# A perceiver block on one core: three blocks with barriers made one, with the work at their seams reordered

**Profiler page.** The page is one execution under the profiler, slowest core; times in us unless marked ns, Lnnn a source line. Parts: engine busy times, 40 slices in busy tenths (PEclk is TensorE's granted clock), DMA queues, the critical chain, the costliest instruction groups (busy, mean ns, idle before and its releaser), DMA issues. The chain is left out here.

```text
span 842.8 us, 12634 instructions
## 1 busy us (share of the span) xinstructions
PE 719.5 (85%) x4738; PEld 579.0 (69%) x4746; DVE 550.9 (65%) x980; ACT 364.8 (43%) x804; POOL 368.0 (44%) x282
## 2 busy tenths in 40 slices
PE   0548769999999999998499897999999999999950
PEld 0437658778777787876377675788888788888730
DVE  7976877656555555546747678654435389757688
ACT  2554435656565656556445365412121333222141
POOL 6451746667777777322510003343434334535003
PEclk9979988999999999999589898899999999999955
DMA  9020000040000000000030001323232323220002
GB/s 343 1 100 26 26 1 26 27 176 26 26 26 28 26 26 27 1 2 1 1 150 0 1 1 65 116 79 110 80 108 80 108 75 106 85 72 1 1 0 100
DMA packets 11228, 47.48 MB, mean 56 GB/s; under 512 B 1888, under 2 KB 2208, under 8 KB 10656
## 3 DMA queue, kind: packets, MB, share of 16 engines
q1 hardware_dynamic: 11168, 46.68, 15.8%
HBM read 44.58 MB, written 2.10 MB: 55 GB/s over the span
## 5 line engine op out<-in xcount | busy, mean ns | idle before, releaser
L1166 POOL TENSOR_TENSOR parts<-raw,parts 128x1536 fp32r<-128x1536 f32 x32 | 114.1, 3566 | 173.3 <-ACT parts L1162 173.3
L149 PE MATMUL ps_kv<-parts 128*128 128x256 f32 (+1 forms) x376 | 131.3, 349 | 0.0
L150 PE MATMUL ps_kv<-parts 128*128 128x256 f32 (+1 forms) x376 | 124.4, 331 | 0.0
L151 PE MATMUL ps_kv<-parts 128*128 128x256 f32 (+1 forms) x376 | 122.8, 327 | 0.0
L149 PE MATMUL ps_qkv<-yT_h,parts 128*128 128x512 f32 x256 | 102.6, 401 | 2.6 <-PEq L1239 2.3
L150 PE MATMUL ps_qkv<-yT_l,parts 128*128 128x512 f32 x256 | 102.1, 399 | 0.0
L151 PE MATMUL ps_qkv<-yT_h,parts 128*128 128x512 f32 x256 | 101.9, 398 | 0.0
L853 DVE SCALAR_TENSOR_TENSOR k_l<-ps_kv,bk,k_h 128x256 fp32r<-128x256 f32 x62 | 30.0, 484 | 107.2 <-ACT k_h L703 107.0
L1654 ACT ACTIVATE xf<-ps_qkv 128x512 f32<-128x512 f32 x32 | 19.1, 596 | 155.1 <-PE ps_qkv L151 155.1
L796 ACT ACTIVATE probs<-ps_s,nmax 128x256 f32<-128x256 f32 x124 | 57.6, 471 | 62.8 <-DVE nmax L969 62.1
L1709 DVE TENSOR_TENSOR z<-ps_qkv,xf 128x512 f32<-128x512 f32 x32 | 22.1, 691 | 95.4 <-PE ps_qkv L151 92.9
(11 more groups left out here) (388 smaller groups left out, 1672.4 us busy)
## 6 DMA issues: line engine op xcount, KB each, us to landing
raw<-in_wffn SPq DMA_DIRECT2D x32, 768.0 KB, 4.2
c_raw<-in_ctxT SPq DMA_DIRECT2D x16, 512.0 KB, 3.4
raw<-in_wqkvT SPq DMA_DIRECT2D x1, 3072.0 KB, 11.6
raw<-in_wkvT SPq DMA_DIRECT2D x4, 512.0 KB, 8.3
out<-raw SPq DMA_DIRECT2D x8, 256.0 KB, 2.1
x_sb<-in_x SPq DMA_DIRECT2D x1, 1536.0 KB, 12.4
raw<-in_wq SPq DMA_DIRECT2D x1, 1024.0 KB, 6.5
raw<-in_wp SPq DMA_DIRECT2D x1, 1024.0 KB, 4.7
```

Source lines behind the costliest of these rows:

```text
L149: nc.tensor.matmul(out_ap, ll, rh, start=start, stop=False)
L150: nc.tensor.matmul(out_ap, lh, rl, start=False, stop=False)
L151: return nc.tensor.matmul(out_ap, lh, rh, start=False, stop=stop)
L1166: nc.gpsimd.tensor_tensor(f_l[:, n % NR], f_raw[:, n % NR], f32(f_h[:, n % NR]), ALU.subtract).then_inc(s_fl, 1)
```

**Starting point.**

| what | us |
|---|---|
| median of 3 runs | 839.55 |
| the profiled execution: its own time / its span | 844.63 / 842.8 |
| PE, PEld busy | 719.5 (85%), 579.0 |
| DVE, ACT, POOL busy | 550.9, 364.8, 368.0 |
| 50 to 60: PE, DVE busy; granted clock | 1.01, 8.76; 0.67 |
| 60 to 80: PE, DVE busy; granted clock | 17.52, 12.40; 0.82 |
| 80 to 120: PE, DVE busy; granted clock | 30.02, 30.95; 0.94 |
| 120 to 360: PE, DVE busy; granted clock | 231.46, 146.76; 0.98 |
| 400 to 410: PE, DVE busy; granted clock | 5.99, 8.25; 0.50 |
| 410 to 420: PE, DVE busy; granted clock | 4.13, 7.71; 0.67 |
| 420 to 430: PE, DVE busy; granted clock | 7.11, 6.63; 0.56 |
| 460 to 800: PE, DVE busy; granted clock | 327.32, 211.76; 0.97 |
| 800 to 843: PE, DVE busy; granted clock | 12.61, 36.61; 0.51 |

**Computes.**

```python
# x: (16, 64, 512), ctx: (16, 256, 512)
x = x + xattn(layernorm(x), ctx)   # q = qdq(x) @ qdq(wq).T + bq; k, v = split(ctx @ wkv.T + bkv); 16 heads
                                   # softmax(q k / sqrt(32)) v; qdq(o) @ qdq(wp).T + bp
x = x + attn(layernorm(x))         # q, k, v = split(rms(x) @ w_qkv.T); w = exp(rms(k))
                                   # y = sigmoid(rms(q)) * cumsum(w v) / (cumsum(w) + 1e-6)
                                   # u, g = split(y @ w_swiglu.T); x + (u * silu(g)) @ w_out.T
x = x + ffn(layernorm(x))          # each row picks one of 64 tiles of 8 columns by the signs of its norm,
                                   # and adds a piecewise linear spline of those columns
def _qdq(x):                       # int8 codes of a row
    s = maximum(max(abs(x), axis=-1) / 127, 1e-8)
    return clip(round(x / s), -127, 127) * s
```

**Change tried.** All three stages become functions per engine, called one after the other in one block. The buffers of the cumulation stage are laid out anew, so that hT_h and some small tiles lie apart from those that attention still uses. Two new waits on s_qd hold GpSimd back in the opening. On TensorE the first norm's turn is issued within attention, and the feed-forward stage's first products are reordered. The diff without changes of indentation, cut to its core:

```diff
-    WP_STEPS, WP_TURN, SPREAD = {4: (0, 3), 5: (3, 8), 6: (8, 13), 7: (13, 18), 8: (18, 23), 9: (23, 28)}, (6, 8, 9, 13), 5
+    WP_STEPS = {4: (0, 1), 5: (1, 4), 6: (4, 6), 7: (6, 9), 8: (9, 10), 9: (10, 13), 10: (13, 15), 11: (15, 17), 12: (17, 18), 13: (18, 20)}
+    NEAR_AT = (3, 4, 8, 11)
+    WP_TURN, SPREAD = (7, 9, 13, 14), 5
+    def w_near(o):
+        return wp_t[:] if o % 2 else o_b
...
     # attention, gpsimd
     split_ctx(1)
     pool.wait_ge(s_xcode, 2)
+    pool.wait_ge(s_qd, 4)
     quantise(1)
+    pool.wait_ge(s_qd, 8)
     for b in range(B):
...
-    for c in range(KC - 1):
-        pool.wait_ge(s_qwh, c + 1)
-        pool.tensor_tensor(qw_l[:, c], qw_raw[:, c], f32(qw_h[:, c]), ALU.subtract).then_inc(s_qwl, 1)
...
     # attention, tensor, in step u
-    if u == 0:
-        pe.wait_ge(s_klo, G)
-        spread(0, ps_pt[:].rearrange("p c i n -> p (c i n)"))
...
+    if u == 0:                      # behind project_k, project_v
+        pe.wait_ge(s_qt, 1)
+        spread(0, ps_m)
...
+    if u == U:
+        pe.wait_ge(s_exp, 2 * U - 2)
+        turn(0)
...
     # attention, scalar
+    def weights_high(c):
+        nc.scalar.activation(qw_h[:, c], qw_raw[:, c], ACT.Copy).then_inc(s_qwh, 1)
+    def near_output_weight(o):
+        act.wait_ge(s_wsc, 2)
+        if o >= 2:
+            act.wait_ge(s_code, KC + o - 1)
+        act_c.link(nc.scalar.activation(w_near(o), w_raw[:, o], ACT.Identity, bias=magic[:, 0:1],
+                                        scale=w_inv[:, 1, o:o + 1]))
+        nc.scalar.activation(w_near(o), w_near(o), ACT.Identity, bias=magic[:, 1:2]).then_inc(s_near, 1)
...
-    if b == B - 1:
-        if g == 0:
-            act.wait_ge(s_qw, 16)
-            act.wait_ge(s_kt, U)
-            act.wait_ge(s_vps, 2 * B)
-        nc.scalar.activation(qw_h[:, g], qw_raw[:, g], ACT.Copy).then_inc(s_qwh, 1)
...
+    if u in NEAR_AT:
+        near_output_weight(NEAR_AT.index(u))
+    if u == U - 1:
+        act.wait_ge(s_qw, 16)
+        act.wait_ge(s_kt, U)
+        act.wait_ge(s_vps, 2 * B)
+        weights_high(0)
+        weights_high(1)
+        norm(0)
     turned_weights(U)
+    weights_high(2)
+    weights_high(3)
+    norm(1)
...
     # attention, vector: opening
-    x_scale(1)
     query(0)
+    x_scale(1)
     v.wait_ge(s_x[1], 16)
-    for t in range(2, 5):
-        row_stats(t)
+    row_stats(2)
     queries_low(0)
-    v.wait_ge(s_dsgn, 1)
-    for n in range(KC):
-        diagonal(n, dsgn[:, n:n + 1])
...
     if u == 0:
         queries_low(1)
-        row_stats(5)
+        v.wait_ge(s_dsgn, 1)
+        for n in range(KC):
+            diagonal(n, dsgn[:, n:n + 1])
+        row_stats(3)
...
     # the other row statistics in steps 2 and 3, x_deviations(OTHERS) in step 4 (before: 3),
     # the diagonals of w_s in step 3 (before: 4); weight_codes(o) now of 5 parts, not 7:
+    src, near_o = w_raw[:, o], w_near(o)
+    def first():
+        v.wait_ge(s_near, KC + o + 1)
+        dve.link(v.scalar_tensor_tensor(src, near_o, f32(nh), src, ALU.mult, ALU.add))
...
-    if u == U:
-        v.wait_ge(s_qwh, KC)
-        v.tensor_tensor(qw_l[:, KC - 1], qw_raw[:, KC - 1], f32(qw_h[:, KC - 1]),
-        ALU.subtract).then_inc(s_qwl_last, 1)
+    if u in (U - 1, U):
+        for c in range(2 * (u - U + 1), 2 * (u - U + 1) + 2):
+            v.wait_ge(s_qwh, c + 1)
+            v.tensor_tensor(qw_l[:, c], qw_raw[:, c], f32(qw_h[:, c]), ALU.subtract).then_inc(s_qwl, 1)
...
     def chunk_low(n):
         nc.gpsimd.wait_ge(s_fh, n + 1)
-        nc.gpsimd.tensor_tensor(f_l[:, n % NR], f_raw[:, n % NR], f32(f_h[:, n % NR]), ALU.subtract).then_inc(s_fl, 1)
+        for w in ((slice(0, D), slice(D, 2 * D), slice(2 * D, WC)) if n < 3 else (slice(0, WC),)):
+            ins = nc.gpsimd.tensor_tensor(f_l[:, n % NR, w], f_raw[:, n % NR, w], f32(f_h[:, n % NR, w]), ALU.subtract)
+        ins.then_inc(s_fl, 1)
...
     # cumulation, vector: norm_roots(LATE) in t == 3 behind mixed(1), not ahead of weighted(2)
...
     # feed-forward, tensor
-    for i, (tgt, off, done, free) in enumerate(((ps_g, KC * P, s_g, s_gate), (ps_u, 0, s_u, s_hid))):
-        if n == 0 and i == 1:
-            cumulate(T - 1)
-            turn_y(T - 2)
-        if n == 1 and i == 1:
-            turn_y(T - 1)
+    for tgt, off, done, free in ((ps_g, KC * P, s_g, s_gate), (ps_u, 0, s_u, s_hid)):
+        if n == 0:
+            pe.wait_ge(s_wv, T - 1)
+            pe.wait_ge(s_we, 2 * T if off == 0 else 2)
+        if n == 1:
+            pe.wait_ge(s_wh, T)
+            pe.wait_ge(s_wv, T)
...
     up(0)
-    for n in range(AHEAD):
+    cumulate(T - 1)
+    turn_y(T - 2)
+    up(1)
+    turn_y(T - 1)
+    up(2)
+    down(0)
+    down(1)
+    for n in range(2, AHEAD):
         up(n + 1)
         down(n)
...
-    # three blocks, one for each stage
+    with nc.Block() as block:
+        @block.tensor
+        def _(pe):
+            attention_tensor(pe)
+            cumulation_tensor(pe)
+            feed_forward_tensor(pe)
...
```

More of the change, by code:

```diff
@@ new lines, in attention_tensor, with turn_weight, spread, turn_x @@
+    def attention_tensor(pe):
+        m_bf = ps_m[:].bitcast(BF16)
+        def turn_weight(n, dst):
+            pe.wait_ge(s_code, n + 1)
+            for c in range(KC):
+                ins = pe.transpose(dst[:, c * P:(c + 1) * P], w_code[:, n % 2, c * P:(c + 1) * P], identb[:])
+            ins.then_inc(s_tp, 1)
+        def spread(i, dst):
+            pe.wait_ge(s_diag, KC * (i + 1))
+            for c in range(KC):
+                ins = pe.matmul(dst[:, c * P:(c + 1) * P], ones[:], diag[:, c], start=True, stop=True)
+            ins.then_inc(s_bc, 1)
+        def turn_x(t):
+            pe.wait_ge(s_xcode, 2 * t + 2)
+            for c in range(KC):
+                pe.transpose(m_bf[:, c * P:(c + 1) * P], x_code[:, c * P:(c + 1) * P], identb[:])
+            pe.matmul(ps_m[:, 2 * P:3 * P], ones[:], x_diag[:], start=True, stop=True).then_inc(s_xt, 1)
+        def project_q(t, groups=range(G)):
+            pe.wait_ge(s_xqT, 2 * t + 2)
+            for g in groups:
+                if t == 0:
+                    pe.wait_ge(s_tpc, g + 1)
+                for c in range(KC):
+                    ins = pe.matmul(ps_m[:, g * P:(g + 1) * P], wqT[:, c, g * P:(g + 1) * P],
+                                    xqT[:, t % 2, c], start=(c == 0), stop=(c == KC - 1))
+            if G - 1 in groups:
+                ins.then_inc(s_qps, 1)
+        def project_k(b, g):
+            pe.wait_ge(s_csplit, b + 1)
+            if b == 0 and g >= 2:
+                pe.wait_ge(s_klo, g - 1)
+            elif b >= 1:
+                pe.wait_ge(s_klo, G * b + g)
+            for c in range(KC):
+                w = slice(g * P, (g + 1) * P)
+                ins = split3(key_bank(b, g), kw_h[:, c, w], kw_l[:, c, w], c_h[:, b % 2, c], c_l[:, b % 2, c],
+                             c == 0, c == KC - 1)
+            ins.then_inc(s_kt, 1)
+        def project_v(b, r, half):
+            if half == 0 and 2 * b + r:
+                pe.wait_ge(s_vsb, 2 * b + r)
+            w = slice(D, 2 * D)
+            m = slice(r * P, (r + 1) * P)
+            for c in range(2 * half, 2 * half + 2):
+                ins = split3(ps_v, c_h[:, b % 2, c, m], c_l[:, b % 2, c, m], kw_h[:, c, w], kw_l[:, c, w],
+                             c == 0, c == KC - 1)
+            if half:
+                ins.then_inc(s_vps, 1)
+        def scores(u):
+            b, g = u // G, u % G
+            pe.wait_ge(s_klo, u + 1)
+            pe.wait_ge(s_qd, 4 * (b + 1))
+            if u == LAST + 1:
+                pe.wait_ge(s_klo, U)
+                pe.wait_ge(s_vsb, 2 * B)
+            elif u > LAST + 1:
+                pe.wait_ge(s_exp, 2 * u - 2)
+            elif u >= 1:
+                pe.wait_ge(s_exp, 2 * u)
+            banks = score_banks(u)
+            for n, (q, k) in enumerate(((qd_l, k_h), (qd_h, k_l), (qd_h, k_h))):
+                for i in range(2):
+                    r = slice(64 * i, 64 * i + 64)
+                    ins = pe.matmul(banks[:, i], q[r, b % 2, g, i], k[r, b % 2, g], start=(n == 0), stop=(n == 2))
+            ins.then_inc(s_s, 1)
+        pe.wait_ge(s_ones, 2)
+        pe.wait_ge(s_const, 16)
+        def turn_q(n):
+            if n >= 2:
+                pe.wait_ge(s_tpc, n - 1)
+            turn_weight(n, ps_o[n % 2][:].bitcast(BF16)[:, 0:D])
+        turn_q(0)
+        pe.wait_ge(s_kwl, KC)
+        project_k(0, 0)
+        project_v(0, 0, 0)
+        turn_x(0)
+        project_k(0, 1)
+        project_v(0, 0, 1)
+        turn_q(1)
+        project_k(0, 2)
+        project_v(0, 1, 0)
+        turn_q(2)
+        project_q(0, range(0, 2))
+        project_k(0, 3)
+        project_v(0, 1, 1)
+        project_q(0, range(2, 3))
+        turn_q(3)
+        project_q(0, range(3, 4))
+        for u in range(U + 2):
+            b, g, t, step = u // G, u % G, u // 8, u % 8
+            if u <= LAST:
+                scores(u)
```

(258 more changed lines are left out.)

1855 lines of the change are left out of this document (772 added, 1083 removed).

**Effect.** The kernel now needs 2.3% less time.

The kernel after takes 822.58 us (median of 4 runs, 819.63 to 825.53) beside 839.75 us before (4 runs, 839.21 to 846.92). The ratio is 0.9765, with a 95% interval of 0.9735 to 0.9795: 2.35% or 19.7 us off. The profiled execution after took 822.77 us, its span is 821.0 us (before: 842.8, in an execution of 844.63 us, which is 4.9 above its kernel's median; so this pair of traces lies further apart than the medians).

The account below looks back on a forecast made before the run. The kernel was taken as bound, where the change acts, by hand-overs in front of TensorE, not its work. 5 + 5 + 6 + 2 = 18 us off 839.5 gave 821 us, 8 times in 10 between 809 and 831.

Parts of the forecast that it names:

- Opening: First scores' 9.1 us wait for qd_l: three VectorE steps moved away (some 3 us), GpSimd held back (about 2); 5 us off.
- Attention to cumulation: After the barrier TensorE waits 5.2 us for normed rows; norm and turn come earlier, VectorE gets three more subtractions; 5 us off.
- Cumulation to feed-forward: Two VectorE steps slowed beside GpSimd's chunks, now cut in three; up(0) covers VectorE's last tile; 6 us, clock 2 more.
- The steady stretches between them: Stretches between the idle windows 50 to 60, 400 to 430 and 518 to 540 us, said to be untouched, as the tail.
- The other side: ScalarE copies and VectorE subtractions delay attention's end beyond the barriers' cost, and VectorE loses the opening's gain: about 842 us.

**Why the prediction was right in its sum, and where one step failed.**

The main cause of the outcome: TensorE waits less at four hand-overs, in attention's opening, between attention and cumulation, between tiles 3 and 4 of the cumulation, and between cumulation and feed-forward. They give 7.0, 4.1, 6.1 and 6.3 us in the first pair of traces (the first is 3 to 5 by all runs), and the reasons differ. The largest single edit is one that the forecast gave nothing: moving the roots of the last two tiles' norms behind the steps that TensorE needs, in the middle of the cumulation stage, took 6.1 us off. On the kernel before alone it measured 0.9926 of its time, 6.2 us. Taking away the two barriers gives 4 to 5 us: with three blocks put back the kernel took 827.51 us, 3.9 us more by the ratios and 4.6 by the traces. The reordered opening gives 3 to 5 us, and the last layer's low parts on VectorE instead of GpSimd 3.5.

- **Opening, 5 us off.** The step said that three VectorE steps taken from in front of the first scores (some 3 us) and a held GpSimd (about 2 us) bring them forward. TensorE's wait for the queries' low parts fell from 9.1 to 6.2 us. The held GpSimd gave 2.4 of it (four parts take 1.76 us instead of 4.14) and the moved steps only 0.5. With the old opening put back the kernel took 825.67 us, 5.3 us more by the ratios, 2.7 by the traces. The size was right within the spread of this stretch; one of its two terms was not.
- **Attention to cumulation, 5 us off.** Measured 4.1. The size was about right and the split was not: I had put the gain on the barrier, the early norm and VectorE's blocked steps together, and booked its three further subtractions as a cost. With the three blocks back this seam loses only 0.9 us. With the subtractions back on GpSimd it loses 3.5 and stands within 0.6 of the kernel before: with ScalarE's copies as late as they now are, moving 5.3 us of work onto the busy engine was the gain. The Trainium skill, SBUF — State Buffer, "Who interferes with whom", has VectorE instructions with two SBUF inputs contend with GpSimd instructions that read SBUF, one waiting for the other to end. The traces agree: 3.90 and 3.13 us for steps of 0.75 and 0.69 whose inputs both lie in SBUF, and an unchanged 0.74 for one that has one of its inputs in PSUM. A step with a single input, in SBUF, was held up as well, 3.52 us for 0.43.
- **Cumulation to feed-forward, 6 us and 2 for the clock.** Measured 6.3 in all. The mechanisms were there: the granted clock of 0.83 and 0.67 before is 1.00 after. But the terms overlap. Undone one by one, the barrier costs 4.5 us, the cut of the chunks 1.9 and the order of TensorE's products 1.6, 8.0 together for 6.3. I had given the cut about 6 us of VectorE's time in full; it takes 4.4 off two steps and 1.9 off the end (and the second of the two steps named, a cast, needs 0.43 us when nothing holds it up, not 0.7). What the clock alone gave was not separated.
- **"The steady stretches between them … are not touched."** This is the step that failed. The diff moves norm_roots(LATE) within tile 3 of the cumulation stage; I listed it and gave it nothing. Before, VectorE stood 2.55 us for an estimate of ScalarE's in front of these small steps, TensorE waited 4.6 us behind them, and the stretch fell from 14.9 to 8.8 us. It is the largest term of any single edit.
- **The sum.** 18 us forecast, 19.7 measured by the ratio (17.2 by the medians). That it fits is luck: the missed 6.1 us stand against a first seam, a second seam and stretches elsewhere that gave about 1, 2 and 1.6 us less than counted, and an opening of about the size counted. With the terms at hand and the missed one added, I would have said 24.
- **The other side.** Two things were to make the kernel slow together. That ScalarE's four copies and VectorE's four subtractions at the end of attention delay the last softmax did not happen: the first seam takes 21.6 to 22.6 us in every kernel with that order, 25.8 before. That the opening's gain is lost again did happen in part, though later than the 60 to 120 us named: a lead of 4 to 7 us at the exponentials of step 8 is one of at most 1.5 at step 14 (about 113 to 153 us).

What stays open: which of the opening's moves carries it beyond the first scores (they were undone together) and what takes part of it back; what the early norm and turn at the first seam give, which were not undone by themselves; and why the last two stretches are 0.4 and 0.7 us longer in the kernel after. Of these, the 0.7 goes with the blocks (the end takes 59.5 us with three and 60.1 with one), and the 0.4 does not (188.1 us with either, 187.7 before).

**What to carry to other kernels.**

Read each engine's list for small steps that wait in front of large ones that another engine needs: a 1 us group of tiny steps behind a 2.55 us wait cost 6.1 us here, and moving it is one line. A barrier cost much where an engine could have begun whole products behind it, and little where its next input was late anyway (4.5 against 0.9 us). At a seam, work moved from GpSimd to a busier VectorE can still be a gain; price a GpSimd subtraction by the VectorE steps that lie beside it. And when two traces of the same code differ, find the step at which they part before giving the difference to the change.

**What the runs showed of the hardware.**

In the opening, before anything that the change touches, VectorE's steps of 0.16 us on two columns last up to 2.3 us each while GpSimd subtracts (9.25 us for four). The kernel before meets three of them and the kernel after two. The code is the same up to there; VectorE's first step, which waits for a transfer of x, starts at 5.07 us in the one and 4.90 in the other, and GpSimd at 10.44 and 10.45. Their timelines, before (three held up) and after (the last free step and the first held up):

```profile
10.46 2.34 DVE L946 TENSOR_TENSOR sd<-sd,rs 128x2 f32<-128x2 f32 x1
12.84 2.27 DVE L133 TENSOR_SCALAR x_nh<-sd 128x2 fp32r<-128x2 f32 x1
15.15 2.25 DVE L134 SCALAR_TENSOR_TENSOR x_nl<-sd,x_nh 128x2 f32<-128x2 f32 x1
```

```profile
10.30 0.16 DVE L962 TENSOR_TENSOR sd<-sd,rs 128x2 f32<-128x2 f32 x1
10.49 2.33 DVE L133 TENSOR_SCALAR x_nh<-sd 128x2 fp32r<-128x2 f32 x1
```

So 0.17 us of a transfer becomes 2.2 us of VectorE's time. All eight traces fall in line: where VectorE's first root step (L106) starts at 7.31 to 7.36 us no step is held up, at 7.44 or 7.45 one, at 7.54 two, at 7.71 three. With the old opening it reaches the end of the stretch: three held steps give first exponentials at 60.6 us and step 63 at 403.5, none gives 56.4 in both traces, and 399.3 and 398.9. With the new opening none gives 53.7 us and one or two 55.5 to 55.9, but step 63 no longer follows the count (396.4 with none, 395.8 to 400.0 with one, 396.5 with two). There the spread has another source, which was not found.
